# Values groups in pairs and a third of the next K projection before the scores, in the first attention of a three-layer block

## What was changed

From the third tile on, values groups 1 and 0 run back to back in the first quarter, and 3 and 2 in the third (in the last tile, group 3 comes in the last quarter); the second and last quarters have none. In these two quarters the first 4 of the 12 products of the next K projection (`AHEAD`) come between the V projection and the scores, and the other 8 follow the scores. The odd groups are now the ones that go through bank 4 and are added up in SBUF, and ScalarE's and GpSimd's copies and sums are put in order for that. After the tiles, the unread products grow from 20 to 32, stand before the values of the last tile, and 7 more come around the transposes of the second normalisation; the products of zeros go from 12 and 5 to 7 and 2.

```diff
         def av_bank(t, w):
-            if w < 2:
-                return 6 + w
-            return 4 if t + 2 < T else w
+            if w % 2 == 0:
+                return 6 + w // 2
+            return 4 if t + 2 < T else 2 + w // 2
...
-            def project_k(t, i):
+            def project_k(t, i, products=slice(0, 3 * C)):
+                if products.start == 0:
+                    if t > 1:
+                        pe.wait_ge(s["kv_evac"], k_step(t, i) - 1)
...
+                    n = 2 * (t - 2) + (1 if t == T - 1 and i == 3 else (i + 1) // 2)
+                    if t >= 2 and n > 0:
+                        pe.wait_ge(s["late_evac"], n)
+                    if i == 0:
+                        pe.wait_ge(s["ctx_hi"], C * t + C)
...
+                for n in range(3 * C)[products]:
+                    u, v = PARTS[n // C]
+                    if i == 0 and n == 2 * C:
+                        pe.wait_ge(s["ctx_lo"], C * t + C)
+                    last = mm(ps[:, k_bank(t, i), :], w_parts[v][:, 0, n % C, i * P:(i + 1) * P],
+                              ctx_parts[t % 2][u][:, n % C, :], start=n == 0, stop=n == 3 * C - 1, skip_group_check=True)
+                if products.stop == 3 * C:
+                    last.then_inc(s["kv_psum"], 1)
...
-            for t in range(1, T):
-                for w in range(C):
-                    project_k(t, w)
-                    project_v(*divmod(C * t + w - 3, B))
-                    if t >= 2:
-                        attend(t - 2, w)
-                    score(t, w)
+            for w in range(C):
+                project_k(1, w)
+                project_v(*divmod(C + w - 3, B))
+                score(1, w)
+            for t in range(2, T):
+                last_tile = t == T - 1
+                project_k(t, 0, slice(0 if t == 2 else AHEAD, 3 * C))
+                project_v(t - 1, 1)
+                attend(t - 2, 1)
+                attend(t - 2, 0)
+                score(t, 0)
+                project_k(t, 1)
+                project_v(t - 1, 2)
+                project_k(t, 2, slice(0, AHEAD))
+                score(t, 1)
+                project_k(t, 2, slice(AHEAD, 3 * C))
+                project_v(t - 1, 3)
+                if not last_tile:
+                    attend(t - 2, 3)
+                attend(t - 2, 2)
+                score(t, 2)
+                project_k(t, 3)
+                project_v(t, 0)
+                if last_tile:
+                    attend(t - 2, 3)
+                else:
+                    project_k(t + 1, 0, slice(0, AHEAD))
+                score(t, 3)
...
             residual_in(0)
             residual_in(2)
-            keep_warm(1, 20)
+            keep_warm(1, 32)
+            attend(T - 1, 0)
             residual_in(3)
-            attend(T - 1, 0)
             out_first()
...
                 transposes(y_ln, 1, b)
+                if b == B - 2:
+                    pe.wait_ge(s["x1_done"], 2)
+                    keep_warm(OUT_BANKS[1], 4)
+            keep_warm(OUT_BANKS[1], 3)
...
-            add_zeros(12)
+            add_zeros(7)
             table_values(0)
-            add_zeros(5)
+            add_zeros(2)
...
                 v_copy(t - 1, 1)
+                if older:
+                    late_copy(t - 2, 1)
...
                 v_copy(t - 1, 3)
+                if older and more:
+                    late_copy(t - 2, 3)
                 exp(t - 1, 6)
-                if older:
-                    late_copy(t - 2, 2)
                 exp(t - 1, 7)
                 s_copy(t, 2)
+                if more:
+                    ctx_split(t + 1, 2)
                 k_copy(t, 3)
                 if more:
-                    ctx_split(t + 1, 2)
                     ctx_split(t + 1, 3)
...
                 v_copy(t, 0)
-                if older:
+                if not more:
                     late_copy(t - 2, 3)
                 s_copy(t, 3)
```

More of the change, by code:

```diff
@@ L126, in program @@
         POOL_PIECES = 6
+        AHEAD = 4
         def raw_of(t):
@@ L441, in weight_ready @@
                 pe.wait_ge(s["wsplit_lo"], n)
-            def project_k(t, i):
[L445 to L457, removed]
+            def project_k(t, i, products=slice(0, 3 * C)):
+                if products.start == 0:
+                    if t > 1:
+                        pe.wait_ge(s["kv_evac"], k_step(t, i) - 1)
+                    elif t > 0:
+                        pe.wait_ge(s["kv_evac"], k_step(t, i))
+                    elif i >= 2:
+                        pe.wait_ge(s["kv_evac"], i - 1)
+                    n = 2 * (t - 2) + (1 if t == T - 1 and i == 3 else (i + 1) // 2)
[3 more added lines that the diff above has]
+                        pe.wait_ge(s["ctx_hi"], C * t + C)
+                    if t == 0:
+                        pe.wait_ge(s["wkv_lo"], 1)
+                for n in range(3 * C)[products]:
[6 more added lines that the diff above has]
+                    last.then_inc(s["kv_psum"], 1)
             def project_v(t, b):
@@ L490, in attend @@
             def attend(t, w):
-                if w == 0 or t == T - 1:
-                    pe.wait_ge(s["v_ready"], B * t + B)
+                pe.wait_ge(s["v_ready"], B * t + B)
                 if t < T - 1:
@@ L505, in attend @@
                     pe.wait_ge(s["attn_pool"], POOL_PIECES * t + 3)
-                if w >= 2 and t + 2 < T:
-                    pe.wait_ge(s["kv_evac"], k_step(t + 2, w) + 1)
+                opens = w % 2 == 1 and t + 2 < T
+                if opens:
+                    pe.wait_ge(s["kv_evac"], k_step(t + 2, w if t + 3 == T and w == 3 else w - 1) + 1)
                 bank = av_bank(t, w)
-                opens = w >= 2 and t + 2 < T
                 probs = piece(t, 2 * w, 2).rearrange("p e (u i q v) -> p (e u) i q v", u=2, i=2, v=2)
@@ L550, in gather @@
             def gather(w):
-                if w == 2:
+                if w == 1:
                     pe.wait_ge(s["s_evac"], 8 * T)
-                pe.wait_ge(s["acc_done"], 2 * (T - 4) + w - 1)
-                mm(ps[:, w, :], ident[:], acc[:, w - 2, :], start=True, stop=False, skip_group_check=True)
+                pe.wait_ge(s["acc_done"], 2 * (T - 4) + w // 2 + 1)
+                mm(ps[:, av_bank(T - 2, w), :], ident[:], acc[:, w // 2, :], start=True, stop=False, skip_group_check=True)
             project_k(0, 0)
@@ L573, in _ @@
             project_v(T - 1, 2)
+            gather(1)
             attend(T - 2, 1)
             project_v(T - 1, 3)
-            for w in range(2, C):
-                gather(w)
-                attend(T - 2, w)
+            attend(T - 2, 2)
+            gather(3)
+            attend(T - 2, 3)
             residual_in(0)
             residual_in(2)
-            keep_warm(1, 20)
+            keep_warm(1, 32)
+            attend(T - 1, 0)
             residual_in(3)
-            attend(T - 1, 0)
             out_first()
@@ L951, in s_copy @@
                 if t >= 2:
-                    act.wait_ge(s["av_done"], C * (t - 2) + w + 1)
+                    act.wait_ge(s["av_done"], C * (t - 2) + (3 if t == T - 1 and w == 2 else 2 * (w // 2) + 2))
                 for u in range(2):
@@ L957, in late_copy @@
             def late_copy(t, w):
-                act.wait_ge(s["av_done"], C * t + w + 1)
+                act.wait_ge(s["av_done"], C * t + (4 if t == T - 3 and w == 3 else w))
                 if t >= 2:
-                    act.wait_ge(s["acc_done"], 2 * (t - 2) + w - 1)
-                copy((late if t > 0 else acc)[:, w - 2, :], ps[:, av_bank(t, w), :]).then_inc(s["late_evac"], 1)
+                    act.wait_ge(s["acc_done"], 2 * (t - 2) + w // 2 + 1)
+                copy((late if t > 0 else acc)[:, w // 2, :], ps[:, av_bank(t, w), :]).then_inc(s["late_evac"], 1)
             def exp(t, p):
@@ L1271, in late_add @@
             def late_add(t, w):
-                pool.wait_ge(s["late_evac"], 2 * t + w - 1)
+                pool.wait_ge(s["late_evac"], 2 * t + w // 2 + 1)
                 if t >= 2:
-                    pool.wait_ge(s["acc_done"], 2 * (t - 2) + w - 1)
-                pool.tensor_tensor(acc[:, w - 2, :], acc[:, w - 2, :], late[:, w - 2, :], ALU.add).then_inc(s["acc_done"], 1)
+                    pool.wait_ge(s["acc_done"], 2 * (t - 2) + w // 2 + 1)
+                n = w // 2
+                pool.tensor_tensor(acc[:, n, :], acc[:, n, :], late[:, n, :], ALU.add).then_inc(s["acc_done"], 1)
             for b in range(B):
@@ L1285, in _ @@
                     normalise(t - 1)
-                if t >= 3:
-                    late_add(t - 2, 3)
+                if 2 <= t < T - 1:
+                    late_add(t - 1, 1)
                 subtract(t)
@@ L1294, in _ @@
                 if 2 <= t < T - 1:
-                    late_add(t - 1, 2)
+                    late_add(t - 1, 3)
                 for b in range(2, B):
```

## The program it belongs to

```python
x = x + xattn(layernorm(x), ctx, ctx)       # the layer that the change touches
x = x + attn(layernorm(x))                  # relative positions
x = x + ffn(layernorm(x))

q = (query @ Wq + bq).reshape(4, 128, 16, 32)
k = (key @ Wk + bk).reshape(4, 2048, 16, 32)
v = (value @ Wv + bv).reshape(4, 2048, 16, 32)
scores = einsum('bqhd,bkhd->hbqk', q, k) / sqrt(32)
attn = softmax(scores.reshape(64, 128, 2048), axis=0)   # over heads and batches
out = einsum('hbqk,bkhd->bqhd', attn.reshape(16, 4, 128, 2048), v) @ Wo + bo
```

## Baseline

| what | before |
|---|---|
| time, median of 3 runs (lowest to highest) | 735.56 us (734.98 to 735.74) |
| time of the profiled execution | 736.95 us |
| its span | 735.1 us |
| TensorE busy, matmuls | 712.8 us (97%) |
| VectorE busy | 629.1 us (86%) |
| ScalarE busy | 489.8 us (67%) |
| GpSimd busy | 501.7 us (68%) |
| chain that ended last, share of TensorE | 78% |

### One profiled run, no edit

How to read it: one execution, slowest core, us unless ns; L and a number is a source line. 1 busy time by engine, 2 the same in 40 slices (tenths; PEclk the granted TensorE clock), 3 DMA queues, 4 the chain that set the end, 5 groups by cost and what they waited for, 6 DMA issues and landing times.

```text
span 735.1 us, 17351 instructions
## 1 busy us (share of the span) xinstructions
PE 712.8 (97%) x7565; PEld 568.2 (77%) x7565; DVE 629.1 (86%) x511; ACT 489.8 (67%) x696; POOL 501.7 (68%) x284
## 2 busy tenths in 40 slices
PE   9999999999999999999999999999989999999987
PEld 8777777777787777877777787877767667787876
DVE  6479999999999999999999999999976457967795
ACT  5578667686776867777686776868634446735682
POOL 0175979889898988989899898987992011044400
PEclk9999999999999999999999999999989999999999
DMA  8310110101101010110101011010010899621101
GB/s 331 125 58 10 50 58 2 58 2 59 36 24 58 2 59 1 59 59 1 59 1 59 11 49 59 2 58 2 2 41 27 289 392 386 265 102 58 58 2 58
DMA packets 15387, 55.74 MB, mean 76 GB/s; under 512 B 1616, under 2 KB 2128, under 8 KB 11728
## 3 DMA queue, kind: packets, MB, share of 16 engines
q1 hardware_dynamic: 15312, 54.64, 20.4%
HBM read 43.16 MB, written 11.47 MB: 74 GB/s over the span
## 4 chain that ended last, share of the span: by engine, by line
PE 78%; DVE 8%; DMA 5%; ACT 5%; issue 2%; SPq 0%; POOL 0%; ACTq 0%; POOLq 0%; DVEq 0%
PE ps L372 25%; PE ps L391 22%; PE ps L487 9%; PE ps L514 7%; DMA rel_scratch<-blocks 4%; PE ps L436 2%; PE ps L764 2%; PE ps L746 1%; ACT v_buf L946 1%; PE ps L524 1%; PE ps L380 1%; DVE extra L1414 1%; DVE extra L1443 1%; DVE ps L1443 1%; PE ps L405 1%
## 5 line engine op out<-in xcount | busy, mean ns | idle before, releaser
L1269 POOL TENSOR_TENSOR s_buf<-s_buf,r_all 128x1024 f32<-128x1024 f32 x93 | 197.0, 2157 | 3.7 <-DVE r_all L1456 3.6
L970 ACT ACTIVATE s_buf<-s_buf 128x1024 f32<-128x1024 f32 x128 | 135.8, 1066 | 9.9 <-DVE s_buf L1436 9.1
L954 ACT COPY s_buf<-ps 128x1024 f32<-128x1024 f32 x128 | 123.3, 1018 | 20.4 <-PE ps L487 20.4
L1414 DVE TENSOR_REDUCE extra<-s_buf 128x128 f32<-128x2048 f32 x48 | 109.5, 2280 | 10.4 <-ACT s_buf L954 10.4
L1436 DVE TENSOR_TENSOR s_buf<-s_buf,ps 128x2048 f32<-128x2048 f32 x48 | 106.9, 2282 | 0.5
L946 ACT COPY v_buf<-ps 128x512 f32<-128x512 f32 x64 | 37.5, 587 | 77.6 <-PE ps L391 58.1
L1236 POOL TENSOR_TENSOR v_buf<-v_buf,extra 128x512 f32<-128x512 f32 x64 | 81.1, 1303 | 7.8 <-ACT v_buf L946 7.8
L1443 DVE TENSOR_REDUCE ps<-s_buf 128x128 f32<-128x4096 f32 x16 | 70.8, 4427 | 16.2 <-ACT s_buf L970 16.1
L1247 POOL TENSOR_TENSOR w_lo<-raw,w_hi 128x2048 fp32r<-128x2048 f32 x5 | 23.1, 4624 | 82.7 <-ACT w_hi L921 82.7
L487 PE MATMUL ps<-q_t,k_t 32*128 32x128 f32 x2048 | 75.1, 283 | 2.4 <-ACT v_buf L946 1.7
L487 PEld LDWEIGHTS ps<-q_t,k_t 32*128 32x128 f32 x2048 | 63.4, 186 | 17.7 <-issue 17.7
(11 more groups left out here) (238 smaller groups left out, 1465.3 us busy)
## 6 DMA issues: line engine op xcount, KB each, us to landing
rel_scratch<-blocks SPq DMA_DIRECT2D x16, 636.0 KB, 10.8
s_buf<-rel_scratch SPq DMA_DIRECT2D x7, 1210.0 KB, 9.7
raw<-in_ctxT SPq DMA_DIRECT2D x8, 1024.0 KB, 4.8
extra<-in_ctxT SPq DMA_DIRECT2D x8, 1024.0 KB, 5.0
raw<-in_Wq SPq DMA_DIRECT2D x2, 1024.0 KB, 6.5
raw<-in_Wv SPq DMA_DIRECT2D x2, 1024.0 KB, 4.9
extra<-in_EvRel SPq DMA_DIRECT2D x1, 2048.0 KB, 12.6
extra<-rel_scratch SPq DMA_DIRECT2D x1, 1210.0 KB, 9.9
```

The source lines that it names most:

```text
L954: copy(piece(t, 2 * w + u).rearrange("p e (u n) -> p (e u) n", u=2), ps[:, 2 * u:2 * u + 2, :]).then_inc(s["s_evac"], 1)
L970: nc.scalar.activation(piece(t, p), piece(t, p), ACT.Exp).then_inc(s["exp_done"], 1)
L1269: pool.tensor_tensor(part, part, spread(r_all, 4), ALU.mult).then_inc(s["attn_pool"], 1)
L1414: nc.vector.tensor_reduce(m_ps if k == 0 else m_next[:, k % 2, :], over_pairs(t, 2 * k, 2), AX.XY, ALU.max).then_inc(s["max_done"], 1)
```

## Measured

The kernel now needs 1.5% less time.

The changed kernel takes 725.21 us (median of 4 runs, 725.05 to 725.73) against 735.60 us of the kernel before beside it: a ratio of 0.9847 with a 95% interval of 0.9821 to 0.9873. In a later job on another chip the same pair gave 0.9839 (0.9816 to 0.9861). The profiled execution took 725.73 us with a span of 723.9 us, 11.2 us less than the span before. The medians lie 10.4 us apart; the rest is that the profiled execution of the kernel before was 1.4 us above its median, the changed one's 0.5 us above its own.

A forecast was written before the change was run, and what follows sets the result against it. TensorE was taken to bound the first attention; 0.65 us in each of 14 tiles (9 us), 2.5 us from the clock after them and 0.5 us from fewer zero products led to 723.5 us, range 718 to 731.

The forecast's parts named there:

- TensorE bounds the tiles: First attention: TensorE sets the pace, busy 30.81 of 31 us; VectorE leaves some 2 us of room per tile.
- A pair saves a switch: Values groups in the tiles: joining two back to back saves 0.22 us, two pairs 0.44 us a tile.
- The wait for the copy of V in the last quarter: Last quarter of a tile: values coming a quarter earlier no longer hold up the V copy, worth 0.22 us.
- The wait until bank 4: In the tiles: freeing bank 4 earlier may give 0.1 us.
- The early K products hide the copy of V: Before the scores: four K products, 1.00 us, must alone hide the 0.59 us V copy; 0.1 us a tile taken back.
- The sum of the tiles: First attention: 0.65 us saved in each of 14 tiles, 9 us, all on the path.
- After the tiles: the clock: Last three values groups and six output products may run at the higher clock after a shorter TensorE gap; counted 2.5 us.
- The fewer products of zeros: After the tiles: fewer zero products later give 0.5 us.
- The strongest way to the other side: Early K products wait 1 us per tile for the context's high part from ScalarE; about 740 us; slower given 0.05.

## Afterwards

### Why the prediction was right

The forecast was 723.5 us with 718 to 731, measured 725.2 us. The main cause of the gain is that TensorE, which sets the pace of the first attention, needs 31.03 us instead of 31.69 us for a tile, 0.66 us less in each of 13 repeats, 8.6 us; with a head start of 0.9 us won once that makes 9.5 us, and the last scores of the first attention start 9.6 us earlier. Of the 0.66 us, 0.31 come from joining the values groups, 0.21 from a wait for the copy of V, and about 0.13 are left for a wait on bank 4 of PSUM.

**TensorE bounds the tiles: right.** In the steady part it was busy 30.81 of 31 us before and 31.00 after, VectorE 29.0 and 29.5. VectorE's room of about 2 us a tile was not used up, and no engine became a new limit.

**A pair saves a switch: right in kind, too large in size.** The forecast took 0.22 us for a pair, from weight loads of 0.85 us. Two groups back to back take 1.97 us until the scores, where single ones took 1.05 to 1.07 each, and with only the first half of the tile unpaired again the tile was 0.157 us longer and the kernel took 730.6 us. So two pairs bring 0.31 us, not 0.44. A second group costs 0.90 us, not 0.85. The steps of the trace add up to the same size: a group starts 0.90 to 0.92 us behind a group of its own kind, values 1.00 us behind V, scores 1.05 to 1.07 us behind values and 1.00 us behind K or V. Joining two groups takes out one change to values (0.10 us) and one from values to scores (0.16 us) and leaves one from K to scores (0.10 us), 0.16 us in all. At these changes the weight loads paused for 0.21 to 0.35 us and began together with their products, where inside the projections they began 0.22 us ahead; the values' loads made 46 such pauses from 115 to 480 us before and 23 after. The Trainium skill's page "TensorE: Matmul & The Clock Gate", section "Part 3: Packing small matmuls — row/col tiling", says that a weight load overlaps with a running product only where the row groups differ. The trace differs from that: in the projections loads of full height ran ahead beside products of full height. No run here took apart what holds the loads back at a change of kind, so the mechanism inside the switch stays open.

**The wait for the copy of V in the last quarter: right.** It was put at 0.22 us. With the second half of the tile unpaired again (and GpSimd's addition where the kernel before had it) the kernel took 728.8 us, the values held the scores for 1.29 us once more, and the tile grew by 0.369 us, of which 0.157 is the switch and 0.21 this wait. The wait until bank 4, which K and values share, has been copied out, put at 0.1 us, is what remains of the 0.66 us: 0.66 - 2 x 0.157 - 0.21 = 0.13 us; in the trace the first K product of that quarter came 1.21 us behind the start of the scores and now comes 1.10 behind. This last share is read from the traces alone.

**The early K products hide the copy of V: right, and better than feared.** 0.1 us a tile was taken back for them; the trace shows none, with the copy done 0.21 us before the scores start. That is close: scores that did wait for this copy started 0.14 us behind its end, so about 0.07 us is to spare. They are not an ornament: without them the same pairs took 748.8 us, 1.6% slower than before the change, with 27 waits of 0.77 us or so for the copy of V, 20.9 us in all. The saved switch is far smaller than the wait that pairing lays bare, so only the two together gain.

**The sum of the tiles came out at 9 us against 9.6 measured because errors cancelled, which was luck.** The pairs were 0.13 us a tile too large, the amount taken back 0.1 us too large, and the repeats were 13, not 14. Not foreseen was the head start: in the first tile with values TensorE waits for ScalarE's copy of scores, 1.81 us before and 0.90 after; one more values group ran inside that wait.

**After the tiles: the clock right, its neighbours missed.** With the longer run of unread products TensorE's idle time before the last tile's first values went from 2.47 to 1.80 us, and the granted clock stayed at full, where it had been 0.74 over 13 us. That was put at 2.5 us, and from these values to the second normalisation it gave 2.64; with 20 unread products again and one residual moved back ahead of these values, the idle time was 3.62 us, the clock 0.74, and the stretch 2.55 us longer. The longer run and the moved residual, which fills a second pause of 0.7 us behind these values, were not tested apart. What the forecast left out is that VectorE brings the last probabilities only 8.4 us earlier while TensorE's list ended 9.6 us earlier, so 1.15 us were given back there. The Trainium skill's page "TensorE: Matmul & The Clock Gate", section "Part 1: The HAM clock gate (the "warmup" mystery)", says that the array's clock is throttled by default and activity releases it; these traces agree, with 0.74 over the 13 us behind the pauses of 2.47 and 3.62 us, products 0.42 us apart at first and 0.23 us apart at the end of them, and 1.00 behind the pause of 1.80 us.

**The fewer products of zeros: right in sign.** They were put at 0.5 us; from their start to the third layer's first queries it was 7.84 us before and 6.86 after, 0.98 us less, read from the two traces alone. The second layer's wait for a transfer took 0.73 us of the whole back in the profiled execution (1.26 before, 1.99 after); it was 1.41 us when the changed kernel was profiled again, so it is not a cost of the change that these runs settle.

With the changes after the tiles alone, the kernel took 0.45% less than before (0.28 to 0.62%), 2.1 to 4.6 us. So the tiles bring most of the gain. The rest works without them, but not independently of them: alone it shortened the stretch from the residuals behind the tiles to the second normalisation by 2.73 us, behind the shorter tiles by 1.49 us, because VectorE's probabilities come later there beside TensorE's list.

**The strongest way to the other side did not come.** It was a wait of the early K products for the context's high part, 1 us a tile, put at about 740 us in all; by the forecast's own terms, 14 such waits on top of 723.5 us, it would have been about 737.5 us. ScalarE had the high part ready 1.32 us before they began. The change also moved one of these splits ahead of the copy of K; no run shows what that alone was worth.

### What to carry to other kernels

When TensorE is the limit, look at the starts of neighbouring groups, not at busy time: a group of products may cost 0.15 us more because of the kind that follows it, and each time the pairing is repeated that counts. Before joining groups, ask what each had been covering; here one had hidden the copy that the next step needed, and a piece of later work of the same length (1.00 us for a copy of 0.59 us and its signals) had to take its place. When a step is moved, move what depends on it in the in-order queues of the other engines as well: one GpSimd addition left ahead of work that was needed sooner cost over 20 us (752.4 against 728.8 us).

### What the runs showed of the hardware that was not expected

An idle time of TensorE of 1.80 us behind a run of unread products left the granted clock at full, while pauses of 2.47 and 3.62 us at the same point, each followed by a second one of 0.7 us, ended in products 0.42 us apart instead of 0.23. In the second layer a pause of 1.96 us for a transfer was followed by 3.58 us for 16 transposes in one execution, and one of 1.99 us by 1.97 us in another, so pauses of the same length went either way.

GpSimd worked off its list in order here: an addition that had to wait 3.92 us for a late copy held a subtraction behind it whose inputs ScalarE had finished over 4 us earlier, and TensorE waited 1.16 us for that subtraction in the next projection.

A change to values or to scores cost TensorE 0.10 to 0.16 us where the profile names nothing that was waited for: its weight loads paused for 0.21 to 0.35 us there, where inside a projection they ran 0.22 us ahead of their products.
